# Two attention layers with one set-up inside the first layer's program

## The diff under test

One object holds the split weights, factors and constants of both layers. The first layer's main block loads and prepares all of it, by pieces that each engine runs ahead of its steps -3 to 1; the raw and scaled weights lie in the half of e that step 1 is the first to write, and in folded. Both layers' blocks for weights and constants are gone. What had been DVE's high parts is on ScalarE now; the second layer's scaling is on ScalarE, its low parts on GpSimd. The second layer fills v_blocks on VectorE and k_blocks and p16 on GpSimd in its main block.

```diff
+class Prepared:                       # both layers' w_hi, w_lo, gain, bias, share, step, mul, inv, and the constants
+    ...
-        w, step = prepare_projections(nc, sc, [...], deltas)        # in both layers
-        with nc.Block() as block:                                   # constants and factors, in both layers
-            ...
+        spare = e[:, 1].rearrange("p u h t n -> p (u h t n)").rearrange("p (w i k n) -> p w i k n", w=2, i=8, k=KT)
+        raw = {key: spare[:, 0, i] for i, key in enumerate(order)}
+        scaled = {key: spare[:, 1, i] for i, key in enumerate(order)}
+        def run(eng, emit, before=None):
+            for t in range(-4, B + 3):
+                if before and t in before:
+                    before[t]()
+                emit(t, t)
 # first layer, sync: x of step -4 is loaded ahead of all this
+                def load_rest():
+                        gain 1, bias 1, raw q k v 1, four steps 1, raw o 1 (vectors_in, raw_in1)
+                        parity, piece, sum_raw, bo_wide (2), spread_sel (consts_in)
+                        gain 2, bias 2, raw q k v o 2 (raw_in2)
+                        four steps 2, bo_wide2 (2), sum_sel2, spread_sel2, head_mask, row_mask, repeat (consts_in2)
+                run(sp, emit, {-3: lambda: sp.dma_start(ident[:], consts["ident"]).then_inc(s["ident_in"], 16), -2: load_rest})
+                sp.wait_ge(s["consts_in2"], 16 * (4 + TT + 5))
 # tensor
+                def shares():
+                    pe.wait_ge(s["vectors_in"], 16 * 6)
+                    pe.wait_ge(s["raw_in1"], 16 * 4)
+                    ...                                       # matmuls for the shares of q, k and v
+                    pe.wait_ge(s["w_hi_out"], 4)
+                    pe.wait_ge(s["w_lo_out"], 4)
+                def share2():
+                    pe.wait_ge(s["raw_in2"], 16 * 6)
+                    ...
+                    pe.wait_ge(s["factors_out"], 1)
+                def selections():
+                    pe.wait_ge(s["consts_in"], 16 * (4 + TT))
+                    pe.wait_ge(s["setup_pool2"], 2)
+                run(pe, emit, {-2: lambda: pe.wait_ge(s["ident_in"], 16), -1: shares, 0: share2, 1: selections})
 # scalar
+                def high_weights():
+                    for i, n in enumerate(("q", "k", "v", "o")):
+                        act.wait_ge(s["scaled_out"], i + 1)
+                        nc.scalar.activation(pre.hi[1, n][:], scaled[1, n], ACT.Copy).then_inc(s["w_hi_out"], 1)
+                    act.wait_ge(s["factors_out"], 1)
+                def second_weights():
+                    act.wait_ge(s["raw_in2"], 16 * 6)
+                    nc.scalar.activation(gain64[:], pre.gain[2][:], ACT.Copy, scale=SW).then_inc(s["gain_out"], 1)
+                    act.wait_ge(s["gain_out"], 1)
+                    for n in ("q", "k", "v", "o"):
+                        for k in range(KT):
+                            ins = nc.scalar.activation(scaled[2, n][:, k], raw[2, n][:, k], ACT.Copy, scale=scale)
+                        ins.then_inc(s["scaled2_out"], 1)
+                    for i, n in enumerate(("q", "k", "v", "o")):
+                        act.wait_ge(s["scaled2_out"], i + 1)
+                        nc.scalar.activation(pre.hi[2, n][:], scaled[2, n], ACT.Copy).then_inc(s["w_hi2_out"], 1)
+                    act.wait_ge(s["consts_in"], 16 * (4 + TT))
+                    act.wait_ge(s["setup_pool2"], 1)
+                def spare_free():
+                    act.wait_ge(s["w_lo2_out"], 4)
+                    act.wait_ge(s["share2_done"], 1)
+                run(act, emit, {-1: high_weights, 0: second_weights, 1: spare_free})
 # vector: scale_weights stands in step -2, behind normalise(0)
+                def low_weights():
+                    for i, n in enumerate(("q", "k", "v", "o")):
+                        dve.wait_ge(s["w_hi_out"], i + 1)
+                        nc.vector.tensor_tensor(pre.lo[1, n][:], scaled[1, n], pre.hi[1, n][:], ALU.subtract).then_inc(s["w_lo_out"], 1)
+                    factors(1, "inverse_out", "factors_out")   # waits for shares_done and consts_in too
+                    dve.wait_ge(s["factors_out"], 1)
+                def second_factors():
+                    dve.wait_ge(s["consts_in2"], 16 * (4 + TT + 5))
+                    factors(2, "inverse2_out", "factors2_out")
+                def preset():
+                    dve.wait_ge(s["factors2_out"], 1)
+                    dve.wait_ge(s["setup_pool2"], 2)
+                run(dve, emit, {-1: low_weights, 0: second_factors, 1: preset})
 # gpsimd
+                def low_second():
+                    nc.gpsimd.memset(p16[:, UNITS // 2:UNITS], BASE).then_inc(s["setup_pool2"], 1)
+                    for i, n in enumerate(("q", "k", "v", "o")):
+                        pool.wait_ge(s["w_hi2_out"], i + 1)
+                        nc.gpsimd.tensor_tensor(pre.lo[2, n][:], scaled[2, n], pre.hi[2, n][:], ALU.subtract).then_inc(s["w_lo2_out"], 1)
+                run(pool, emit, {-2: first_preset, -1: second_preset, 0: low_second})
 # second layer, vector and gpsimd
+                nc.vector.memset(v_blocks[:], 0.0).then_inc(s["v_preset"], 1)
+                nc.gpsimd.memset(k_blocks[:], 0.0).then_inc(s["k_preset"], 1)
+                    if t == -1:
+                        nc.gpsimd.memset(p16[:], BASE).then_inc(s["p_preset"], 1)
+                        pool.wait_ge(s["k_preset"], 1)
```

More of the change, by code:

```diff
@@ L243, in split_matmul, with __init__, self_attention @@
     return ins
-def self_attention(nc, x, weights, norm, deltas, consts, x1):
+class Prepared:
+    def __init__(self, nc, stack):
+        sc = Scope(nc, stack, "pre_")
+        self.sc = sc
+        self.hi, self.lo, self.gain, self.bias, self.share, self.step, self.mul, self.inv = {}, {}, {}, {}, {}, {}, {}, {}
+        for layer in (1, 2):
+            for n in ("q", "k", "v", "o"):
+                self.hi[layer, n], self.lo[layer, n] = (sc.sb(f"w{n}{layer}_{part}", [P, KT, D], F16) for part in ("hi", "lo"))
+                self.step[layer, n] = sc.sb(f"step_{n}{layer}", [P, 1])
+                self.mul[layer, n] = sc.sb(f"mul_{n}{layer}", [P, 1])
+                self.inv[layer, n] = sc.sb(f"inv_{n}{layer}", [P, 1])
+            self.gain[layer], self.bias[layer] = sc.sb(f"gain{layer}", [P, KT]), sc.sb(f"bias{layer}", [P, KT])
+            self.mul[layer, "score"] = sc.sb(f"mul_score{layer}", [P, 1])
+        self.share[1, "q"], self.share[1, "k"], self.share[2, "q"] = (sc.sb(n, [P, KT]) for n in ("share_q1", "share_k1", "share_q2"))
+        self.share[1, "v"] = sc.sb("share_v1", [P, D])
+        self.ident = sc.sb("ident", [P, P])
+        self.piece = sc.sb("piece", [P, 2])
+        self.half_power = sc.sb("half_power", [P, TT])
+        self.minus_base = sc.sb("minus_base", [P, N], F16)
+        hm = H // KT
+        q = -(-hm * M // P)
+        self.bo_wide2 = sc.sb("bo_wide2", [P, TT * D])
+        self.sum_sel2 = sc.sb("sum_sel2", [P, q, 32])
+        self.spread_sel2 = sc.sb("spread_sel2", [P, q, 2 * KT, P], F16)
+        self.head_mask = sc.sb("head_mask", [P, hm])
+        self.head_mask16 = sc.sb("head_mask16", [P, hm], F16)
+        self.row_mask = sc.sb("row_mask", [P, q, 64], F16)
+        self.repeat = sc.sb("repeat", [M, q, P], F16)
+def self_attention(nc, pre, x, weights, norm, deltas, consts, x1, next_weights, next_norm, next_deltas):
     UNITS, HU = H // 2, 2
@@ L267, in self_attention @@
         sc = Scope(nc, stack, "a1_")
[L268 to L275, removed]
+        wq_hi, wk_hi, wv_hi, wo_hi = (pre.hi[1, n] for n in ("q", "k", "v", "o"))
+        wq_lo, wk_lo, wv_lo, wo_lo = (pre.lo[1, n] for n in ("q", "k", "v", "o"))
+        q_share, k_share, v_share = (pre.share[1, n] for n in ("q", "k", "v"))
+        ident, piece, half_power, minus_base = pre.ident, pre.piece, pre.half_power, pre.minus_base
+        q_mul, k_mul, v_mul, o_mul, score_mul = (pre.mul[1, n] for n in ("q", "k", "v", "o", "score"))
         bo_wide = sc.sb("bo_wide", [P, TT, D])
-        ident = sc.sb("ident", [P, P])
         sum_raw = sc.sb("sum_raw", [P, 4, 2, 32])
@@ L312, in self_attention @@
         y = sc.sb("y", [P, 2, TT, D])
+        spare = e[:, 1].rearrange("p u h t n -> p (u h t n)").rearrange("p (w i k n) -> p w i k n", w=2, i=8, k=KT)
+        order = [(layer, n) for layer in (1, 2) for n in ("q", "k", "v", "o")]
+        raw = {key: spare[:, 0, i] for i, key in enumerate(order)}
+        scaled = {key: spare[:, 1, i] for i, key in enumerate(order)}
+        bias_wide = folded[:, 0].rearrange("p h n -> p (h n)")[:, 0:KT * P].rearrange("p (k n) -> p k n", k=KT)
         scores_ps = sc.ps_pair("scores_ps", [P, HU, TT, N])
@@ L329, in self_attention @@
         stored = [s["stored0"], s["stored1"]]
-        def run(eng, emit):
-            run_steps(eng, emit, ahead=4, behind=3, unroll=B)
```

(98 more changed lines are left out.)

80 lines of the change are left out of this document (33 added, 47 removed).

## What the kernel has to compute

```python
def _attn(x, ctx, wq, wk, wv, wo, bo, dq, dk, dv, dw):      # 16 heads of 16 channels
    q, k, v = x @ wq, ctx @ wk, ctx @ wv                     # split in heads
    sim = einsum('bhid,bhjd->bhij', _fq(q, dq, 128, 8), _fq(k, dk, 128, 8)) * SCALE
    attn = softmax(sim)
    out = einsum('bhij,bhjd->bhid', _fq(attn, dw, 0, 8), _fq(v, dv, 128, 8))
    return out @ wo + bo                                     # _fq: round to 8 bits at step d, and back

h1 = _ln(x, ln1_g, ln1_b)
x = _attn(h1, h1, a1_wq, a1_wk, a1_wv, a1_wo, a1_bo, d_q1, d_k1, d_v1, d_w1) + x
h2 = _ln(x, ln2_g, ln2_b)
x = _attn(h2, context, a2_wq, a2_wk, a2_wv, a2_wo, a2_bo, d_q2, d_k2, d_v2, d_w2) + x
```

## Baseline

| | before |
|---|---|
| time, median of 3 | 3266.82 us |
| the profiled execution: its own time, its span | 3263.96 us, 3262.0 us |
| TensorE busy | 3016.0 us, 92% |
| VectorE busy | 2426.4 us, 74% |
| ScalarE busy | 2022.1 us, 62% |
| GpSimd busy | 1539.5 us, 47% |
| mean granted clock of TensorE | 0.964 |

### One profiled run, no edit

The page is one execution under the profiler, slowest core; times in us unless marked ns, Lnnn a source line. Parts: engine busy times, 40 slices in busy tenths (PEclk is TensorE's granted clock), DMA queues, the critical chain, the costliest instruction groups (busy, mean ns, idle before and its releaser), DMA issues. The chain is left out here.

```text
span 3262.0 us, 86316 instructions
## 1 busy us (share of the span) xinstructions
PE 3016.0 (92%) x32716; PEld 2152.8 (66%) x32716; DVE 2426.4 (74%) x4971; ACT 2022.1 (62%) x3683; POOL 1539.5 (47%) x1843
## 2 busy tenths in 40 slices
PE   4999999999999399999998399999999999999995
PEld 3666666666666278888887356666666666666664
DVE  3998999998998488888887366666666666666653
ACT  3888888888888166666665045555555555555553
POOL 4777777777777266666664022222222222222211
PEclk9999999999999699999999599999999999999996
DMA  1011111111110112112221200000000000000000
GB/s 52 31 41 35 35 34 35 35 41 35 34 35 21 55 55 61 61 61 61 61 62 50 76 26 24 31 31 31 31 31 31 31 31 24 31 31 23 18 16 27
DMA packets 93277, 125.07 MB, mean 38 GB/s; under 512 B 33186, under 2 KB 43202, under 8 KB 92482
## 3 DMA queue, kind: packets, MB, share of 16 engines
q1 hardware_dynamic: 92866, 119.56, 11.4%
HBM read 69.19 MB, written 50.33 MB: 37 GB/s over the span
## 5 line engine op out<-in xcount | busy, mean ns | idle before, releaser
L569 ACT ACTIVATE a_e<-a_scores_ps,a_score_mul 128x1024 f32<-128x1024 f32 x512 | 575.3, 1124 | 138.5 <-PE a_scores_ps L400 138.5
L681 DVE TENSOR_TENSOR a_p<-a_e,a_spread_ps 128x1024 uint8<-128x1024 f32 x512 | 597.5, 1209 | 83.1 <-PE a_spread_ps L427 83.1
L757 POOL TENSOR_TENSOR a_folded<-a_e 128x512 f32<-128x512 f32 x384 | 480.9, 1274 | 77.6 <-DVE a_z L669 53.1
L1739 ACT ACTIVATE ff_gate<-ff_g_ps,ff_bias_g 128x512 f32<-128x512 f32 x256 | 175.8, 687 | 428.5 <-PE ff_g_ps L242 426.2
L1798 DVE SCALAR_TENSOR_TENSOR ff_u<-ff_a_ps,ff_bias_a,ff_gate 128x512 f32<-128x512 f32 x256 | 191.2, 747 | 333.9 <-PE ff_a_ps L242 238.8
L1090 ACT ACTIVATE a_e<-a_scores_ps,a_score_mul 128x512 f32<-128x512 f32 x320 | 215.2, 693 | 164.9 <-PE a_scores_ps L1003 164.8
L242 PE MATMUL ff_out_ps<-ff_w_hi,ff_u_hi 128*128 128x256 f16 x1024 | 280.3, 274 | 0.0
L242 PE MATMUL ff_out_ps<-ff_w_lo,ff_u_hi 128*128 128x256 f16 x1024 | 280.1, 274 | 0.0
L242 PE MATMUL ff_out_ps<-ff_w_hi,ff_u_lo 128*128 128x256 f16 x1024 | 280.1, 274 | 0.0
L2040 POOL TENSOR_TENSOR ff_rstd<-ff_var_eps,l_half_power 128x4 f32<-128x4 f32 x32 | 32.3, 1010 | 440.4 <-DVE ff_var_eps L1784 440.4
L1204 DVE TENSOR_TENSOR a_p<-a_e,a_spread_ps 128x512 uint8<-128x512 f32 x320 | 214.0, 687 | 24.1 <-PE a_spread_ps L1024 23.9
(11 more groups left out here) (318 smaller groups left out, 8505.6 us busy)
## 6 DMA issues: line engine op xcount, KB each, us to landing
a_xs<-x_dram SPq DMA_DIRECT2D x64, 256.0 KB, 2.7
x<-a_y SPq DMA_DIRECT2D x64, 256.0 KB, 2.5
a_x_ring<-x SPq DMA_DIRECT2D x64, 256.0 KB, 2.7
x<-a_x_ring SPq DMA_DIRECT2D x64, 256.0 KB, 2.8
ff_x<-x SPq DMA_DIRECT2D x32, 512.0 KB, 3.7
out_dram<-ff_z_wide SPq DMA_DIRECT2D x32, 512.0 KB, 2.8
a_ctx<-ctx_turned_dram SPq DMA_DIRECT2D x64, 77.0 KB, 2.6
ff_ctx<-ctx_dram SPq DMA_DIRECT2D x32, 154.0 KB
```

What stands on the lines that cost most here:

```text
L569: nc.scalar.activation(e[:, j % 2, u], scores_ps, ACT.Exp, scale=score_mul[:, 0:1]).then_inc(s["exp_out"], 1)
L681: nc.vector.tensor_tensor(p_bytes[u], e[:, j % 2, u], spread_ps[u % 2][:].unsqueeze(2).to_broadcast([P, HU, TT, N]), ALU.mult).then_inc(s[ ...
L757: nc.gpsimd.tensor_tensor(folded[:, u], e[:, j % 2, u, :, 0], e[:, j % 2, u, :, 1], ALU.add).then_inc(s["fold_out"], 1)
L1739: nc.scalar.activation(gate[:, f % 2], g_ps[f % 2][:], ACT.Gelu, bias=bias_g[:, f:f + 1], scale=1.0 / (SZ * SW)).then_inc(s["gate_out"], 1)
```

## Forecast, written ahead of the run

Idle set-up at the two layers' beginnings was taken to lie on every engine's path. The sum 23 + 19 - 1.5, about 41 us off 3266.8, gave 3226 us, with a range of 3215 to 3239.

## Timing with the edit

New time over old: 0.9868, so faster.

| | before | after |
|---|---|---|
| time, median | 3267.27 us (4 runs, 3263.96 to 3268.09) | 3222.22 us (4 runs, 3221.38 to 3225.61) |
| ratio, 95% interval | | 0.9868 [0.9855, 0.9882] |
| the profiled execution: its time, its span | 3263.96 us, 3262.0 us | 3225.61 us, 3223.8 us |
| mean granted clock of TensorE | 0.964 | 0.963 |

The kernel is 45.1 us faster by the medians and 38.2 us by the two profiled spans: the profiled execution was the fastest of before and the slowest of after. In a second comparison on another occasion the gain was 40.9 us (3264.84 against 3223.96 us). The forecast was 3226 us, from 3215 to 3239.

The account below looks back on a forecast made before the run.

Parts of the forecast that it names:

- two mechanisms: At both attention layers' beginnings: idle set-up removed comes off the whole time, 23 us at the second and 19 us at the first.
- the idle stretch at the change of layers goes whole: Between the layers: all 26.7 us of the second layer's own set-up go; net 23 us after what is given back.
- The given-back part: Second beginning: 0.9 us for clearing some twenty more semaphores, about 2.5 us more for filling v_blocks and p16.
- the start is shortened by less than its set-up: First beginning: q rounded near 19, but ScalarE's 6.5 us on second-layer weights puts the first exponential near 32.5; gain 19 us.
- GpSimd's subtractions cost 1 us more on the path: First beginning: GpSimd's four subtractions delay the first folds, perhaps by 1 us more on the path.
- an empty block behind the second layer costs half a microsecond: Behind the second layer: an empty block was said to cost half a microsecond.
- the steps of both layers keep their time: Main part of both attention layers: the 64 steps of each keep their instructions.
- The rival of the forecast: 128 attention steps: serial extra loads, waits and placement cost over 0.35 us each, about 3271 us; within 0.2% 0.03, slower 0.02.

## Looking back

### Why the prediction was right, and which terms were mis-sized

The main cause of the 45 us (3267.27 to 3222.22 us; 40.9 us in a second comparison): two stretches in which no sequence was worked on, because all engines waited for weights, constants and factors, became shorter by about 25.5 and 19 us. Between the layers, the time from the last y of the first layer to the first load of the second fell from 32.56 to 7.09 us (y is the first layer's result for one sequence). At the start, the first y came at 80.77 instead of 99.75 us. The steps in between take 15.76 us each in both kernels. Each half was also made alone and paid in its own place: with the second layer's set-up put back the first y came 23.0 us sooner than before, with the first layer's put back the gap between the layers shrank by 25.5 us.

The forecast of 41 us was right in its two mechanisms. Its nearness to the measured 45.1 and 40.9 us is in part luck: the two beginnings gave 44.5 us where 41 were added up for them (23, and 19 less 1), several terms missed by 1 to 2.5 us in both directions, and the other stretches of single traces differ by 1 to 4 us.

**That the idle stretch at the change of layers goes whole: right, and its price was 2 us better than said.** 26.7 us were to go and 3.4 to come back, net 23. The net was 25.5 up to the first load and 25.3 up to the second layer's first exponential (17.0 us behind the first load before, 17.1 after). The given-back part was the mis-sized term. The way from the last y to the block behind it grew by 1.2 us (0.9 was said for clearing some twenty more semaphores, and was drawn from no trace). That growth was not tried by itself, but the trace of before bears out its size: from the end of one block's last work to the next block's first load it took 0.26 us (33.79 to 34.05), and 0.93 us where a block that clears seven semaphores stands between (20.80 to 21.73). Less 0.26 us for that block itself, this is an estimate of 0.06 us for each, 1.2 us for twenty. The fills, for which about 2.5 us had been added, cost nothing that shows: VectorE's fill of v_blocks took 2.19 us and ended as the first x landed, and GpSimd filled p16 while it had nothing else to do. The forecast had taken 4.37 us, GpSimd's time for the same tile. VectorE's row is a fill of 2560 uint32 elements where the kernel asks for 5120 float16. The Trainium skill, "VectorE: DVE Perf Modes", section "Zero memsets can be issued as uint32 (trn2)", says that a fill costs one cycle per element whatever the type, so zeros over two-byte elements can be issued as half as many four-byte ones. The trace agrees: 2560 elements took 2.19 us on VectorE, and at nearly the same time per element GpSimd took 2.23 us for 2560 of float16 and 4.37 us for 5120. With the first layer's set-up put back alone the gap was 7.07 us as well, so this half stands by itself.

**That the start is shortened by less than its set-up, because ScalarE makes the second layer's weights there: right.** Said: q rounded near 19 us and the first exponential at 32.5. Measured: 19.44 and 30.46, so the gain there was 21.4 and not 19. Two terms were mis-sized. ScalarE's work took 4.9 us, not 6.5: its eight half-tiles start 0.33 us apart, where the estimate took 0.5 from a rounding with bias. And ScalarE was free for it 6.1 us behind the start of the rounding of q, not 6.9, as it did not have to wait for the first scores before it could begin. That this work is on the path is shown by leaving it out: without the second layer's split the first exponential came at 25.32 us and the first y at 75.41 us, 5.4 us sooner. The kernel took 3218.32 us, 5.6 us less than the changed one in the same comparison, though the two intervals overlap. With the second layer's set-up put back alone, and so no such work in the first, the first y came 23.0 us sooner than before, against 19.0 for the whole change.

**That GpSimd's subtractions cost 1 us more on the path: not so, and the first step costs more than was said.** From the first exponential to the first y the changed kernel takes 2.4 us longer than before (50.3 against 47.9), but 2.2 of them remain with the subtractions left out, and 2.4 with the second layer's set-up put back. The subtractions run beside ScalarE's 4.9 us. The likely cause stood in no term of the sum: it is the fill of half of p16 (the buffer of rounded weights), 3.51 us on GpSimd, which now stands ahead of the next sequence's normalisation and the first folds, GpSimd's partial sums of the exponentials. The folds start 6.6 to 6.7 us behind the first exponential in all three, and 3.2 us behind it before. TensorE's clock is lower there too (0.87 to 0.89 instead of 0.93 over 48 us), and no run tells the cause from this rival.

**That an empty block behind the second layer costs half a microsecond: it does not show.** From the second layer's last y to the first load of the next part it took 6.96 and 7.16 us in two traces of before and 6.63 and 6.65 in two of after. No run shows the half microsecond of this term: where two blocks follow each other in the trace of before, the step from one to the next takes 0.26 us, and no run has an empty block alone.

**That the steps of both layers keep their time: right.** 945.72 and 945.45 us for sixty steps of the first, and for the whole of the second layer 680.8 and 681.4 us in two traces of before, 682.0 and 681.8 in two of after. The rival of the forecast, over 0.35 us more per step through the changed placement of tiles, did not happen.

**What the profile hid.** The profiled spans differ by 38.2 us, the medians by 45.1 and in a second comparison by 40.9. The two profiled executions happen to be the fastest of before and the slowest of after. One difference is the end of the first layer: its last three steps took 37.85 us in the first trace of before and 41.74 in the first of after, which looks like a loss of 4 us. But the unchanged kernel took 39.83 us in a second trace, the changed one 40.03, and a variant without the second layer's split 37.85 and 41.94. It goes with the clock granted there (a mean of 0.85 in the short ones, 0.73 at 39.8 and 40.0 us, 0.70 in the long ones), and no cost of the change is shown by it. Nor is one ruled out: the longest ends came only in kernels with a changed first layer, and there are only two traces of before. What stays open: everything behind the first load of the third part, the same code in all kernels, took 1465.4 and 1465.7 us in two traces of before, 1466.8 and 1467.5 in two of after, and up to 1470.9 in other variants. Whether that is chance too, these few traces can't say.

The two halves made alone do not add up in the times: 19.7 us with the second layer's set-up put back and 13.9 with the first's, against 40.9 for both. The difference of 7.3 us is not clear of noise, as each of the three gains is known to some 5 us. Two things are paid in each half and only once in the whole: the end of the first layer was a long one in both traces (41.8 us against 37.85 before), and each has twenty more semaphores to clear than before. At the marks of the two beginnings themselves (the 61st y, and the gap between the layers) the halves give 42.3 us and the whole 44.7.

### What to carry to other kernels

In this kernel a stretch in which every engine waits for set-up was worth its full length, and the set-up of a later stage could be prepared inside an earlier one; what it costs there is the time of the one engine that the first real result waits for, here 4.9 us of ScalarE for 25.5 us won. So read the host stage for that engine before choosing where to put the work, and count the fills that move there with it. And when two single traces differ by a few microseconds at a place where TensorE runs out of work, look at the granted clock there, and take a second trace of the unchanged kernel before the difference is laid at the change's door.

### What the runs showed of the hardware

A fill on GpSimd can stop VectorE. Before, VectorE's product over 128x256 float32 elements took 3.19 us while GpSimd filled p16 from 25.22 to 32.15 (timeline of before):

```profile
25.22 6.93 POOL L352 MEMSET a_p<- 128x8192 f16 x1
29.35 3.19 DVE L358 TENSOR_SCALAR a_sum_sel<-a_sum_raw,a_dw 128x256 f32<-128x256 f32 x1 [8.54 <-DMA a_bo_wide<-L_xattn_a_bo_dram]
32.08 0.31 POOL L353 MEMSET a_minus_base<- 128x256 f16 x1
```

After, the same product with no fill beside it took 0.38 us (shown above). It is no accident of one trace: in a second trace of before the product took 2.85 us, and 3.08 with the first layer's set-up put back, each time ending within 0.2 us of the fill. A small product of the changed kernel, over 128x2 elements, shows the same. It took 0.17 us at 4.57 and at 13.94, and 1.62 us beside the fill of half of p16, with which it ended:

```profile
27.67 3.51 POOL L934 MEMSET a_p<- 128x4096 f16 x1
28.45 0.75 DVE L789 BATCH_NORM_STATS2 a_moments<-a_xs 128x6 f32<-128x256 f32 x2 [2.68 <-DMA a_xs<-x_dram]
29.58 1.62 DVE L797 TENSOR_SCALAR a_var_eps<-a_mean_var 128x2 f32<-128x2 f32 x1
```

The moments beside the same fill took 0.75 us, as elsewhere, so not every instruction of VectorE is held. The Trainium skill, "SBUF — State Buffer", section "Who interferes with whom", says that a `tensor_scalar` of VectorE can enter a mode with two ports, one pair of which is shared with GpSimd, and that whoever comes second is then blocked until the other is done. Both traces agree: VectorE's 3.19 us end 0.4 us behind the fill that had begun first, and its 1.62 us within 0.1 us of the later one. Which mode the products ran in, no row shows. Before the change VectorE was the last to end in that block, at 33.79, 1.4 us behind GpSimd.
